# A graph kernel's setup and scatter put into one program, with the node degrees counted in the message stage

## The edit

The setup program is merged into the scatter program. The span check is loaded and run first; the x product follows in the same program, with the x blocks loaded 640 columns at a time and ScalarE copying into `aggd`; all four table fills are issued by ScalarE's queue; M is zeroed half by VectorE and half by ScalarE instead of by GpSimd. The first 16 dense tiles are put ahead of the first scatter step. `same` is made for four tiles by one instruction and the weights move into `hot`. The one-hot digit count is gone: the ScalarE instruction that makes the window one-hots of the message stage also accumulates a count per window row, these go to memory in four batches and come back broadcast to all partitions, and VectorE adds each window into `deg` (128 x 3200), kept on chip for the final stage. Another path of the kernel, not taken with this data, uses two tables where it used four.

```diff
-            with nc.Block() as block:
...
-                    sp.dma_start(kw[:, :, :], a["K"].rearrange("(c p) n -> p c n", p=P)).then_inc(s_kw, 16)
-                    sp.dma_start(chk[:, :, :], a["dst_row"].rearrange("o (p g e) -> (o p) g e", g=4, e=P)).then_inc(s_chk, 16)
...
-                    pool.memset(M[:, :, :], 0.0).then_inc(s_m, 1)
...
-                    for b in range(n_tiles // DB):
-                        if b >= 2:
-                            dve.wait_ge(s_cnt, b - 1)
-                        cols = slice(b * DB, (b + 1) * DB)
-                        dve.tensor_tensor(lohot[:, b % 2, :, :], iotab[:, None, 0:W].broadcast_to([P, DB, W]),
-                                          lo[:, cols][:, :, None].broadcast_to([P, DB, W]), ALU.is_equal)
-                        dve.tensor_tensor(hihot[:, b % 2, :, :], iotab[:, None, 0:NK].broadcast_to([P, DB, NK]),
-                                          hi[:, cols][:, :, None].broadcast_to([P, DB, NK]), ALU.is_equal).then_inc(s_digit, 1)
-                    dve.wait_ge(s_cnt, n_tiles // DB)
-                    dve.tensor_copy(degc[:, :], ps_d[0:W, 0:NK]).then_inc(s_deg, 1)
...
-            dense_at.setdefault(t * SUB1 // ND, []).append(t)
+            dense_at.setdefault(t - PRE if t < PRE else (t - PRE) * SUB1 // (ND - PRE), []).append(t)
...
+                        sp.dma_start(chk[:, :, :], a["dst_row"].rearrange("o (p g e) -> (o p) g e", g=4, e=P)).then_inc(s_chk, 16)
+                        sp.dma_start(dci[:, :], a["dst_col"]).then_inc(s_dst, 16)
+                        sp.dma_start(kw[:, :, :], a["K"].rearrange("(c p) n -> p c n", p=P)).then_inc(s_kw, 16)
+                        load_x(0)
...
+                        rows(0)
+                        rows(1)
+                        sp.wait_ge(m_tab0, 3)
+                        for g in range(NI):
+                            sp.wait_ge(s_xst[g], 16)
...
+                        dve.memset(M[:, 0:MZ, :], 0.0)
...
+                                dve.tensor_tensor(same[:, r, :, :], srow[:, r, :, :],
+                                                  src_c[:, t:t + 4][:, :, None].broadcast_to([P, 4, P]), ALU.is_equal)
...
-                        for s in range(4 * NQD + 8):
+                        for s in range(-PRE, 4 * NQD + 8):
...
+                        act.dma_start(bias[:, :], a["b0"].broadcast_to([P, D])).then_inc(s_bias, 16)
+                        act.wait_ge(s_zero, 1)
+                        for r in range(TABLES - 1, -1, -1):
+                            if r == 0:
+                                act.wait_ge(s_bias, 16)
+                            fill = (zero if r else bias)[:, :]
+                            act.dma_start(table[r].rearrange("(p n) c -> p n c", p=P),
+                                          fill[:, None, :].broadcast_to([P, TR // P, D])).then_inc(s_tables[r], 16)
+                        for h in range(MZ, NB):
+                            mz = act.copy(M[:, h, :].rearrange("p (r c) -> p r c", c=D), zero[:, None, :].broadcast_to([P, DM // D, D]))
+                        mz.then_inc(s_m, 1)
...
+                        for b in range(NB):
+                            xk_block(b)
...
+                        for i, g in enumerate(x_order):
+                            pool.wait_ge(s_xcp, (i + 1) * BPI)
+                            pool.dma_start(xk_d[g * NPI:(g + 1) * NPI, :].rearrange("(s p) c -> p s c", p=P),
+                                           aggd[:, g * BPI:(g + 1) * BPI, :]).then_inc(s_xst[g], 16)
...
+        BD = 40
+        batches = [(b, min(b + BD, NBW)) for b in range(0, NBW, BD)]
...
+            for b in range(b0, b1):
+                at = first + 40 + b - b0
+                if at < n_tiles:
+                    deg_at.setdefault(at, []).append(b)
+                else:
+                    late.append(b)
...
+                            for m in cnt_at.get(k, []):
+                                b0, b1 = batches[m]
+                                sp.wait_ge(m_cnt, m + 1)
+                                if m >= 2:
+                                    sp.wait_ge(m_deg, batches[m - 2][1])
+                                sp.dma_start(cnt_d[b0:b1, :].rearrange("b p -> p b"), cnt[:, b0:b1],
+                                             allow_slow_non_contiguous=True).then_inc(m_cst, 16)
+                                sp.wait_ge(m_cst, 16 * (m + 1))
+                                sp.dma_start(cntb[:, m % 2, 0:b1 - b0, :], cnt_d[b0:b1, :].rearrange("b p -> (b p)")[None, :]
+                                             .rearrange("o (b p) -> o b p", p=W).broadcast_to([P, b1 - b0, W])).then_inc(m_cld[m % 2], 16)
...
+                            dve.memset(deg[:, :], 0.0)
...
+                        def degree(b):
+                            m, i = divmod(b, BD)
+                            at = dve.value_load(mbase_i[0:1, win_tiles[b][0]:win_tiles[b][0] + 1], min_val=0, max_val=NP - W)
+                            if i == 0:
+                                dve.wait_ge(m_cld[m % 2], 16 * (m // 2) + 16)
+                            if b:
+                                dve.wait_ge(m_deg, b)
+                            cols = deg[:, bass.ds(at, W)]
+                            dve.tensor_tensor(cols, cntb[:, m % 2, i, :], cols, ALU.add).then_inc(m_deg, 1)
...
+                        for b in late:
+                            degree(b)
...
                             act.activation(lhs[0:W, q:q + n, :], sq[:, b % 2, 0:n * P].rearrange("p (j e) -> p j e", e=P),
-                                           ACT.Relu, bias=1.0, scale=-1.0).then_inc(m_pick, n)
+                                           ACT.Relu, bias=1.0, scale=-1.0,
+                                           accum_out=cnt[:, b:b + 1]).then_inc(m_pick, n)
```

More of the change, by code:

```diff
@@ L40 @@
 TABLES = 4
+GT = 2
 D = 256
@@ L96, in build @@
     DP = 128
-    P1 = 36
+    P1 = 33
+    PRE = 16
+    CONST_STEPS = 9
     DM = 768
@@ L514, in window_tables @@
-        def window_tables(dve, s_tab, more):
-            seq = [0]
-            def step(ins):
-                seq[0] += 1
-                ins.then_inc(s_tab, 1)
-                dve.wait_ge(s_tab, seq[0])
-            step(dve.tensor_scalar(base[:, :], base[:, :], float(W), None, ALU.add))
-            step(dve.tensor_copy(base_i[:, :], base[:, :]))
-            more(step)
-            return seq[0]
         d_xk = sem("d_xk")
@@ L538, in build @@
         q_win = sems("q_win", 2)
+        q_one = sem("q_one")
         q_hot = sem("q_hot")
@@ L547, in build, with window_tables, step @@
         q_add = sems("q_add", 12)
+        def window_tables(dve, s_tab, more):
+            seq = [0]
+            def step(ins):
+                seq[0] += 1
+                ins.then_inc(s_tab, 1)
+                dve.wait_ge(s_tab, seq[0])
+            step(dve.tensor_scalar(base[:, :], base[:, :], float(W), None, ALU.add))
+            step(dve.tensor_copy(base_i[:, :], base[:, :]))
+            more(step)
+            return seq[0]
         NQD = (n_tiles - ND) // 4
@@ L562, in neighbour_fast @@
             with st:
+                it_i = sb(st, "it_i", [P, KC], I32)
+                ip_i = sb(st, "ip_i", [P, 1], I32)
+                ones = sb(st, "ones", [P, P])
+                dci = sb(st, "dci", [P, n_tiles], I32)
+                chk = sb(st, "chk", [QT, 4, P], I32)
+                real = sb(st, "real", [QT, 4, P])
+                mn = sb(st, "mn", [QT, 4])
+                mx = sb(st, "mx", [QT, 4])
+                wfirst = sb(st, "wfirst", [QT, 4])
+                sfirst = sb(st, "sfirst", [QT, 4])
+                dfirst = sb(st, "dfirst", [QT, 4])
+                wide = sb(st, "wide", [QT, 6])
+                reach = sb(st, "reach", [QT, 3])
+                odd = sb(st, "odd", [QT, 7, 4])
+                bad = sb(st, "bad", [QT, 1])
+                fast = sb(st, "fast", [P, 1])
+                many = sb(st, "many", [P, 1])
+                far = sb(st, "far", [P, 1])
+                relD = sb(st, "relD", [P, ND])
+                src_i = sb(st, "src_i", [P, ND], I32)
+                src_h = sb(st, "src_h", [P, ND])
+                kw = sb(st, "kw", [P, 2, D])
+                xt = sb(st, "xt", [P, 2, 2, NPI])
                 srow = sb(st, "srow_q", [P, 2, 4, P], I32)
                 win = sb(st, "win_q", [P, 2, D])
+                one = sb(st, "one_q", [P, 2, 4, SW])
                 hot = sb(st, "hot_q", [P, 2, 4, SW])
@@ L585, in _, with load_x, rows @@
                     def _(sp):
-                        sp.dma_start(xkd[:, :, :], xk_d[0:DM, :].rearrange("(k p) c -> p k c", p=P)).then_inc(d_xk, 16)
-                        for k in range(NQD):
+                        xT = a["xT"].rearrange("(c p) n -> p c n", p=P)
+                        def load_x(i):
+                            g = x_order[i]
+                            if i >= 2:
+                                sp.wait_ge(s_xmm, (i - 1) * BPI)
```

(156 more changed lines are left out.)

271 lines of the change are left out of this document (46 added, 225 removed).

## The program it belongs to

```python
def _L0_gnn_ref(x, edge_row, edge_col, edge_val, kernel, bias):
    gathered = edge_val[:, None] * x[edge_col]
    agg = jax.ops.segment_sum(gathered, edge_row, num_segments=N_NODES)
    return jax.nn.relu(jnp.matmul(agg, kernel) + bias)

def _L1_gnn_ref(h, edge_index, edge_attr, eW1, eb1, eW2, eb2, nW1, nb1, nW2, nb2, ln_gamma, ln_beta):
    src, dst = edge_index[0], edge_index[1]
    m_in = jnp.concatenate([h[src], h[dst], edge_attr], axis=1)
    m = _mlp(m_in, eW1, eb1, eW2, eb2)
    agg = jax.ops.segment_sum(m, dst, num_segments=h.shape[0])
    h_upd = _mlp(jnp.concatenate([h, agg], axis=1), nW1, nb1, nW2, nb2)
    return _layer_norm(h + h_upd, ln_gamma, ln_beta)

    ...
    edge_index = jnp.stack([src, dst])
    x = _layernorm(x + _L0_gnn_ref(x, src, dst, edge_weight, L0_gnn_kernel, L0_gnn_bias))
    x = _layernorm(x + _L1_gnn_ref(x, edge_index, edge_attr_64, ...))
```

## Where the time went without the edit

| what | before |
|---|---|
| median of three runs | 1428.24 us (1427.81 to 1432.59) |
| profiled execution, its own time | 1437.34 us |
| span of the profile | 1435.6 us |
| TensorE busy | 1173.3 us (82%) |
| VectorE busy | 827.9 us (58%) |
| ScalarE busy | 610.8 us (43%) |
| GpSimd busy | 813.2 us (57%) |
| DMA moved | 268.00 MB, mean 187 GB/s |
| mean granted TensorE clock | 0.904 |

### Its profile

How to read it: one execution, slowest core, us unless ns; L and a number is a source line. 1 busy time by engine, 2 the same in 40 slices (tenths; PEclk the granted TensorE clock), 3 DMA queues, 4 the chain that set the end, 5 groups by cost and what they waited for, 6 DMA issues and landing times. The chain is left out here.

```text
span 1435.6 us, 20865 instructions
## 1 busy us (share of the span) xinstructions
PE 1173.3 (82%) x4757; PEld 534.2 (37%) x4757; DVE 827.9 (58%) x2329; ACT 610.8 (43%) x1354; POOL 813.2 (57%) x695
## 2 busy tenths in 40 slices
PE   5546767868798928895999999979988888699996
PEld 3443433323366613342222222222233333255554
DVE  7687767868854526544555555635555555323345
ACT  1104554544422202233666666646766776311000
POOL 6104888877887722335777777746766664023222
PEclk9756787877999968997999999989999999899998
DMA  9806888787887758887999999979899999212210
GB/s 323 274 1 125 127 127 124 117 149 118 125 126 112 102 118 273 288 279 221 304 286 273 271 272 267 284 231 268 251 272 261 267 259 239 67 58 68 72 39 31
DMA packets 171855, 268.00 MB, mean 187 GB/s; under 512 B 22844, under 2 KB 107325, under 8 KB 171724
## 3 DMA queue, kind: packets, MB, share of 16 engines
q0 software_dynamic: 62832, 136.02, 43.1%
q1 hardware_dynamic: 102060, 123.62, 30.1%
q10 hardware_dynamic: 6832, 6.95, 1.4%
HBM read 199.97 MB, written 66.52 MB: 186 GB/s over the span
## 5 line engine op out<-in xcount | busy, mean ns | idle before, releaser
L1261 POOL DMA_INDIRECT gat_ma<-A_scratch,sci x392 | 374.5, 955 | 178.8 <-issue 97.5
L1379 PE MATMUL ps_p_ma<-rhs_ma,lhs_ma 128*128 128x512 f32 x784 | 407.2, 629 | 55.7 <-DMA lhs_ma<-in_eaT 34.8
L797 POOL DMA_INDIRECT table_scratch<-msg_q,idx_q x204 | 318.2, 1560 | 145.8 <-ACT msg_q L701 85.0
L1344 ACT ACTIVATE gat_ma<-gat_ma 128x512 f32<-128x512 f32 x392 | 240.7, 622 | 165.3 <-DVE gat_ma L1283 165.2
L1283 DVE TENSOR_TENSOR gat_ma<-ps_p_ma,gat_ma 128x512 f32<-128x512 f32 x392 | 259.0, 680 | 10.2 <-PE ps_p_ma L1379 9.8
L1379 PEld LDWEIGHTS ps_p_ma<-rhs_ma,lhs_ma 128*128 128x128 f32 x784 | 124.2, 191 | 294.2 <-DVE gat_ma L1283 137.7
L732 PE MATMUL ps_k_d<-kr_d,lw_d 128*128 128x250 f32 (+3 forms) x376 | 160.9, 551 | 69.9 <-DVE M L648 35.5
L1301 DVE TENSOR_TENSOR sumT<-ps_t_ma,sumT 128x128 f32 x264 | 75.0, 284 | 134.9 <-PE ps_t_ma L1398 132.2
L732 PEld LDWEIGHTS ps_k_d<-kr_d,lw_d 128*128 128x128 f32 x376 | 76.8, 236 | 136.7 <-issue 90.9
L1390 PE MATMUL ps_a_ma<-gat_ma,hot_ma 128*32 128x512 f32 x784 | 104.6, 606 | 1.9 <-ACT gat_ma L1344 1.9
L680 ACT ACTIVATE sq_d<-iotaK,nlo 128x128 f32<-128x128 f32 x188 | 74.0, 394 | 57.8 <-PEq L322 57.8
(11 more groups left out here) (150 smaller groups left out, 1475.8 us busy)
## 6 DMA issues: line engine op xcount, KB each, us to landing
rhs_ma<-B_scratch SPq DMA_DIRECT2D x132, 128.0 KB, 6.4
srow_q<-in_src_row SPq DMA_DIRECT2D x51, 256.0 KB, 3.9
part<-table_scratch SPq DMA_DIRECT2D x20, 640.0 KB, 6.2
drow_ma<-in_dst_row SPq DMA_DIRECT2D x98, 128.0 KB
lhs_ma<-in_eaT SPq DMA_DIRECT2D x98, 128.0 KB, 6.5
table_scratch<-zero SPq DMA_DIRECT2D x2, 3328.0 KB, 19.8
win_q<-xk_scratch SPq DMA_DIRECT2D x204, 32.0 KB
A_scratch<-ao SPq DMA_DIRECT2D x25, 256.0 KB, 3.6
```

The costliest lines, as they stand in the source:

```text
L797: pool.indirect_dma_start(table[i % TABLES][:, :], bass.IndirectOffsetOnAxis(ap=idx[:, s:s + 1], axis=0), msg[:, s, :], None, compute_op=A ...
L1261: pool.indirect_dma_start(gat[:, t % NGAT, :], None, A_d[:, :], bass.IndirectOffsetOnAxis(ap=sci[:, t:t + 1], axis=0)).then_inc(m_gat[t % ...
L1344: act.activation(gat[:, t % NGAT, :], gat[:, t % NGAT, :], ACT.Relu).then_inc(m_relu, 1)
L1379: pe.matmul(ps_p[:, t % 4, :], lhs[:, t % (4 * NQ), :], rhs[:, b % 4, :], start=True, stop=True).then_inc(m_prod, 1)
```

## Forecast, written ahead of the run

It took setup, where the degree count holds back the scatter, and the scatter, paced by GpSimd's indirect adds, to matter. Sum: 1428 - 46 (earlier start) - 4 (VectorE) + 8 (stores, loads) + 20 (end adds) = 1406 us, range 1378 to 1424.

## Measured

Slower: a run takes 4.0% more time than it did.

The changed kernel takes 1486.45 us (median of four runs, 1484.36 to 1495.3) against 1430.41 us for the kernel before in the same runs: a ratio of 1.0397, 95% interval 1.0342 to 1.0453. It is 56 us slower. The profiled execution has a span of 1482.5 us, 46.9 us more than the one before.

A forecast was written before the change was run, and what follows sets the result against it.

The forecast's parts named there:

- the price of the counting: Message stage and its end: about 8 us for count stores and broadcast loads, about 20 us for degree adds.
- The setup: Before the scatter: without one-hot pairs, full DMA limits, xk at about 62 us, first add about 76 us, 46 us gained.
- The three casts: Setup, on VectorE: casts of 16.3 us each beside GpSimd's memset of M, before the one-hot pairs.
- The scatter: Stage of 204 GpSimd adds, 379 us in all: an earlier start moves its end one to one.
- a lighter VectorE: During GpSimd's indirect adds: VectorE has a little less work, worth perhaps 4 us.
- The late adds: Behind the last tile: 52 serial degree adds on VectorE at 0.38 us each, about 20 us on the end.
- The message loop: Message stage, bound by TensorE: four count stores and broadcast loads cost about 8 us; degree adds fit VectorE's slack.
- The way to the other side: Message stage: count stores stall loads, some 15 us more per batch, say 1450 us; slower by over 0.5%: 0.07.

## Afterwards

### Why the prediction was wrong

The main cause of the slowdown is that the degree count was moved into the message stage and to its end, and costs 86 us there: with all counting taken out of the message stage the changed kernel took 1400.3 us, and with it 1486.5. Everything else in the change gains about 32 us against the 1431.9 us that the kernel before took beside that run. The forecast was 1406 us, a gain, with a range up to 1424. The step that failed is the price of the counting, 28 us in the forecast: 20 for the adds behind the last tile, at 0.38 us each where they took 0.75, and 8 for the loop of the message stage (from its first product on TensorE to its last), which grew by 44.9 us, 35.3 of them gone without the counting. Loading and reckoning the adds' column numbers alone makes 46.5 of the 86 us: with the columns fixed the kernel took 1439.9 us.

**The setup: the direction right, the limit wrong.** The forecast was that removing the 55 us of one-hot pairs would bring the first scatter add from about 122 us to 76 us. It came at 84.8 us, 37.8 earlier. The forecast took the DMA for the limit, with xk in memory at about 62 us. The first read of xk was issued at 72.9 us, and from there to the first add it took 11.9 us, where 14 had been allowed. The timeline of the changed kernel shows what held xk up, ScalarE:

```profile
1.17 22.20 ACTq L580 DMA_DIRECT2D table_scratch<-zero  x3
23.41 9.05 ACTq L580 DMA_DIRECT2D table_scratch<-bias  x1
32.49 1.28 ACT L583 ACT_TABLE_LOAD   x1 [32.49 <-issue]
33.78 9.62 ACT L583 COPY M<-zero 128x768 f32<-128x768 f32 x13
43.31 0.63 ACT L588 COPY aggd<-ps_m_q 128x256 f32<-128x256 f32 x2
...
43.72 13.19 PE L652 MATMUL ps_m_q<-kw,xt 128*128 128x256 f32 x52 [29.08 <-ACT aggd L588]
```

All four fills of the scatter tables, 3.3 MB each, are issued by ScalarE's own queue, and nothing else ran on that engine before 32.5 us; then it zeroed its half of M, and the first block of the x product was copied out at 43.3 us, where TensorE had begun it at 10.9 us and then waited 29.1 us for these copies. Before, ScalarE issued two fills and copied from 15.9 us on. The forecast counted the bytes of the fills, not the time in which they hold the engine that issues them. This is read from the timeline; no run moved the fills to another queue or put the one-hot pairs back alone. The three casts that the forecast names at 16.3 us each were no term of its sum: they ran over one another, from 1.5 to 18.1 us.

**The scatter: the size right.** It was said that its 204 adds follow their start one to one, 4 us faster: 391.3 us before, 387.2 after. That a lighter VectorE makes these 4 us was not tested. The stage had been reckoned at 379 us before, with all 85.0 us of waits for messages taken off; 72.8 of them lie in the setup, and with these alone off it comes to 391 us. What the change gained, it kept until the message stage began, 40.7 us earlier.

**The late adds: the right mechanism, half the size.** The forecast put the 52 adds behind the last tile at 0.38 us each, 20 us in all. They took 0.75 us each, and the gap from the last message product to the final stage grew by 42.6 us, to 57.6. The missing part is the address. Each add goes to a column read from a table, and VectorE's sequencer needs 304 + 190 + 23 ns for the read, the register work and the test. With the columns fixed, and every wait kept, 52 adds took 13.58 us, 0.26 us each, and the kernel 1439.9 us: the addresses are 46.5 us of the 86. In the profiled executions the gap is shorter by 27.9 us without them (57.6 to 29.7) and the loop by 18.6 (607.3 to 588.7). The row was there to be read: the sums into M of the kernel before load their columns the same way, in the same times, as the trace of before shows for that line:

```profile
L642 DVEq TENSOR_LOAD <-mbase_i x124: 296/307/722, 116.5 to 389.4; - x124
L642 DVEq FUSED_REGOPS  x124: 190/190/200, 117.1 to 389.7; - x124
L642 DVEq SEQ_ASSERT  x124: 23/23/35, 117.3 to 389.9; - x124
```

I had taken the price from the sums into sumT, at 0.284 us. That was a busy time and not a time from start to start, of sums that share one load between two and that mostly wait for TensorE anyway.

**The message loop: 8 us forecast, 44.9 us measured.** 35.3 of them go with the counting, since without it the loop takes 572.0 us. Two things were named, stores of counts that stall the queue of loads, and adds on VectorE, which was said to have slack. Both are there, and both were taken too lightly. The queue of loads in the changed kernel, around the first store of counts (L1228) and the broadcast load behind it (L1231):

```profile
862.15 0.67 SPq L1228 DMA_DIRECT2D cnt_scratch<-cnt_ma  x1
878.57 0.35 SPq L1231 DMA_DIRECT2D cntb_ma<-cnt_scratch  x1
878.97 1.25 SPq L1211 DMA_DIRECT2D drow_ma<-in_dst_row  x1
```

For 16.4 us that queue starts nothing new. Three of the stores hold 40 x 64 counts, 10 KB in four-byte pieces, and took 14.9 to 16.4 us from issue to landing; the last, of 3 KB, took 11.6. A store of 256 KB in rows took 3.4 us. The Trainium skill (DMA: Bandwidth & Descriptors, Specifications) asks for pieces of 512 B or more for full rate. The trace agrees with these times, and with 7765 more packets under 512 B than before; no run tried the store in larger pieces. The waits view shows where it ends, at the second store (issued at 1089.8 us): TensorE's waits from 1085 to 1125 us, then ScalarE's from 1088 to 1125 (who waited for whom, us in total, times, longest).

```profile
PE ps_a_ma L1401 <- ACT gat_ma L1355: 12.0, 1, 12.0
```

```profile
ACT sq_ma L1340 <- DMA drow_ma<-in_dst_row: 18.7, 1, 18.7
```

ScalarE waits 18.7 us in one piece for destination rows that come through the same queue, and TensorE 12.0 us for ScalarE. The stores, loads and accumulation without the adds cost 31 us: with the adds left out the kernel took 1431.2 us.

VectorE had slack on average, 316 of 562 us busy in the loop, but the adds stand between the instructions that TensorE waits for. In the changed kernel, stretch 909.6 to 989.6 us, where a run of adds falls, then nearly the same stretch with the adds left out, then the same with the adds at fixed columns:

```profile
909.60:989.60 80.00, 65.42 (x212) 18.58 (x208) 46.44 (x124) 44.35 (x88) 46.26 (x49) 1.00 0.84 238
```

```profile
910.90:990.90 80.00, 75.16 (x259) 22.64 (x258) 43.55 (x99) 53.84 (x109) 55.04 (x58) 1.00 1.04 270
```

```profile
909.60:989.60 80.00, 74.40 (x248) 21.71 (x251) 48.75 (x138) 52.58 (x105) 53.75 (x56) 1.00 0.92 263
```

TensorE does 212 matmuls where it does 259 without the adds and 248 with the adds at fixed columns, at a granted clock of 1.00 in all three, and VectorE is busy for only 46 of 80 us. Most of what delays the chain is VectorE's sequencer at the addresses, which counts as idle.

**The two halves of the loop.** With only the adds in place, the stores left out, the loop was 4.4 us longer than without any counting; with only the stores, 8.4 us; with both, 35.3 us. The 4.4 us are not the price of the adds: each number is one execution, and another wait differs between them. All these kernels load the weights of the final stage through the same queue in the middle of the loop. In the run without any counting these loads kept the queue from 880.75 us to the next destination rows at 898.06 us, and TensorE then waited 15.2 us in one piece:

```profile
880.75 0.59 SPq L1235 DMA_DIRECT2D nw<-in_nW  x1
...
898.06 0.72 SPq L1212 DMA_DIRECT2D drow_ma<-in_dst_row  x1
```

```profile
PE ps_p_ma L1390 <- ACT lhs_ma L1350: 15.2, 1, 15.2
```

In the run with the adds alone the same loads kept the queue for 7.6 us, and TensorE had no wait above 4 us in the loop; in the kernel before it was 13.5 us, with one wait of 8.2. With TensorE's waits above 4 us taken off, the loop lasts 554.2 us before, 556.8 without counting, 562.1 with the stores alone, 576.4 with the adds alone and 584.7 with both. So the adds cost about 20 us of the loop, the stores 5 besides their long waits, and both 28: the halves nearly add up. Of the 9.6 us that the loop keeps without any counting, 7.0 are the longer wait behind the weights; the zeroing of `deg` ahead of the first sums explains about 3, since the first sum on VectorE came 6.8 us after the first product, 3.7 before. Why the weights held the queue for 17.3 us in one execution and 7.6 in another stays open, and so does what ScalarE's accumulation costs by itself.

**The way to the other side** had been priced at 1450 us, with each of four stores costing 15 us. The stores' share measured, 31 us, is half of that. Only the first two stores had loads of the loop behind them, with TensorE waits of 10.6 and 12.0 us; the third was issued at 1228.0 us, after the last of these loads. The address loads, which it did not name, are the larger part.

### What to carry to other kernels

Work that is taken off the critical path at the start must not be put where nothing runs beside it: the 52 late adds cost 40 us by themselves, because the tail of this stage had no other work to hide them. Price a small instruction by its time from start to start in a row like the one that you plan, with its address load and register work (0.75 us here, where 0.23 was busy), and look for the sequencer's own rows, which are not in the busy time. A queue that feeds the bounding engine should not wait for a store of four-byte pieces, and a compute engine that issues large fills is not free to compute until they are issued.

### What the runs showed of the hardware

- An add of 128 x 64 on VectorE at a fixed address that waits for the one before starts 0.26 us after it, and 0.75 us after it when its column is first loaded from a table on chip (0.23 us busy in both). An add of 128 x 128 with its column already in a register, in the sums into sumT, starts 0.55 us after the one before (0.29 busy). The profile names the add before as the releaser where the column is loaded, though with the same wait and a fixed address the idle time is nearly gone.
- Issuing three fills of 3.3 MB held ScalarE's queue for 22.2 us (0.63 us for the shortest of the three, 11.85 for the longest), and a fourth for 9.05 us; the engine computed nothing until then.
- A store of 10 KB in four-byte pieces took 14.9 to 16.4 us to land, four to five times a store of 256 KB in rows (3.4 us); one of 3 KB in such pieces took 11.6 us.
